# One batch ahead of the loop, a feed-forward as one centred product, and weights as a product with 0 and 1

## The edit

Only batch 0 is normalised and multiplied by `enc_q` ahead of the loop; batch 1's normalisation moves to GpSimd, and its transposes and products between the groups of the first two units. The key norms take the metric in the small matrix `MH` in place of a scaled copy `QM2` of all squared queries. The matrices of the setup move to GpSimd and ScalarE. Of the feed-forward, the residual is formed transposed (`X1T`), and one product with `CM` gives its centred rows and, from the centred and scaled feed-forward matrix, the unscaled result; ScalarE squares the first for the variance and scales the second, and TensorE adds it to the residual formed once more. GpSimd multiplies the exponential by 0 or 1 where it added 1024 to the exponent. The context of the last unit is divided, added to and multiplied on VectorE. The DMA layouts of `x` and `out` become one run per partition. The core of the diff:

```diff
-LEFT_OUT = 1024.0
+LEFT_OUT = -2.0 ** -30
@@ GpSimd
-                    g.tensor_tensor(Y[:, u % 2], Y[:, u % 2], U[:, u % 2], ALU.add).then_inc(exponent_ready, 1)
+                    g.tensor_tensor(frame, Y[:, u % 2], U[:, u % 2], ALU.mult).then_inc(weights_ready, 1)
...
-                if known(k, SUPERS):        # refined, scaled, gated
+                if known(k, LAST):
...
+                if i == 0:
+                    normed1(UNITS + 1)      # 2 and 3 follow; each two tensor_tensor of 128x512
@@ ScalarE
                     a.activation(U[:, u % 2], R[:, u % 2], ACT.Relu, bias=eps[:, 3:4],
-                                 scale=LEFT_OUT / -OUTSIDE).then_inc(left_out_ready, 1)
+                                 scale=1.0 / TAKEN).then_inc(left_out_ready, 1)
-                    a.activation(frame, Y[:, u % 2], ACT.Exp, scale=-1.0).then_inc(weights_ready, 1)
+                    a.activation(Y[:, u % 2], Y[:, u % 2], ACT.Exp, scale=-1.0).then_inc(decay_ready, 1)
...
-                    a.activation(X1[:], pA, ACT.Copy).then_inc(x1_copied, 1)
+                    a.activation(X1T[:], pX, ACT.Copy).then_inc(x1t_copied, 1)
...
+                    for c in range(2):
+                        ins = a.activation(squared[:, c], pZ[:, c, 0], ACT.Square, accum_out=sq2[:, c:c + 1])
...
-                        ins = a.activation(XN2[:, c], X1[:, c], ACT.Identity, bias=shift2[:, c:c + 1],
-                                           scale=rstd2[:, c:c + 1])
+                        ins = a.activation(ZR[:, c], pZ[:, c, 1], ACT.Copy, scale=rstd2[:, c:c + 1])
...
-                    a.activation(H2[:], pT, ACT.Identity, bias=mod[:, 3, b:b + 1],
-                                 scale=mod[:, 4, b:b + 1]).then_inc(h2_ready, 1)
@@ VectorE
-                        v.bn_stats(stats2[:, c], X1[:, c]).then_inc(stats2_found, 1)
...
-                    v.bn_aggr(mv2[:, 0], stats2[:, 0])
-                    v.bn_aggr(mv2[:, 1], stats2[:, 1]).then_inc(mv2_ready, 1)
...
+            def last_product():
+                dve.wait_ge(context_ready, SUPERS)
...
+                then(v.tensor_scalar(DEN[:], pD, 1e-8, None, ALU.add))
+                then(v.reciprocal(RD[:], DEN[:]))
+                then(v.tensor_tensor(CR[:], pC, RD[:], ALU.mult))
+                then(v.tensor_tensor(CG[:], CR[:], G[:], ALU.add))
+                need(dve, base_ready, LAST)
+                v.tensor_tensor(O[:].rearrange("p (s t) -> p s t", s=NS), CG[:].rearrange("p (s t) -> p s t", s=NS),
+                                streams(Q, column(LAST), SQ), ALU.mult).then_inc(last_o_ready, 1)
...
+            for w in range(UNITS):
+                strided(w)
+            moments1(4)
+            minus_abs(0)
+            moments1(5)
+            metric(0)
+            dve.wait_ge(metric_ready, 1)
+            first_expand()
+            moments1(6)
+            moments1(7)
@@ TensorE
-                        own = QM2[:, at:at + GQ + WINDOW]
+                        own = Q2[:, at:at + GQ + WINDOW]
...
-                        t.matmul(o[s * PQ:(s + 1) * PQ], co("minus_head"), spans, start=False, stop=False)
+                        t.matmul(o[s * PQ:(s + 1) * PQ], MH[:, i // SB], spans, start=False, stop=False)
...
-                    for s in range(NS):
-                        for e in range(2):
-                            for h in range(4):
-                                t.matmul(pD[h * PQ:(h + 1) * PQ, s * SQ:(s + 1) * SQ], ones[:, e, :],
-                                                WT[:, :, s, :, 2 * h + e], start=(e == 0), stop=(e == 1))
+                    for e in range(2):
+                        for h in range(4):
...
+                            t.matmul(pD[h * PQ:(h + 1) * PQ], ones[:, e, :], taken, start=(e == 0), stop=(e == 1))
...
+            def residual_t(k):
...
+                        t.matmul(pX[:, c * P:(c + 1) * P], X[:, 2 * k + c, :], ident, start=(c == 0), stop=False)
...
+                    t.matmul(pX, DEC[:, k // SB], O[:], start=False, stop=True).then_inc(x1t_ready, 1)
+            def centred(k):
...
+                        last = t.matmul(pZ[:, c].rearrange("p m d -> p (m d)"), X1T[:, c * P:(c + 1) * P],
+                                        CM[:, k // SB].rearrange("p m d -> p (m d)"), start=True, stop=True)
+            def base(k):
...
+                    t.matmul(pY, ident, X[:, 2 * k:2 * k + 2, :], start=True, stop=False)
+                    t.matmul(pY, co("row0")[0:1, :], ROW[:, b:b + 1].to_broadcast([1, 2, D]), start=False, stop=False)
...
+                        last = t.matmul(pY[:, c], O[:, c * P:(c + 1) * P], DEC[:, b], start=False, stop=False)
+            def added(k):
...
+                    t.matmul(pY, ident, ZR[:], start=False, stop=True).then_inc(y_ready, 1)
...
             def body(i):
...
                 scores(i, 1)
...
                 weights_t(n - 1, 3)
                 context(i - 1)
+                centred(i - 2)
 
                 scores(i, 2)
...
-                normed_t(i - 2)
-                norms(i)
+                base(i - 2)
...
                 scores(i, 3)
-                feed_forward(i - 2)
                 weights_t(n + 1, 1)
+                need(pe, zr_ready, i - 1)
+                norms(i)
...
                 values(i)
-                attention(i - 1)
+                added(i - 2)
...
                 scores(i + 1, 0)
...
                 weights_t(n + 2, 2)
...
+                residual_t(i - 1)
```

More of the change, by code:

```diff
@@ L309, in store @@
                     need(sp, out_ready, k + 1)
-                    rows = out[k * TOK:(k + 1) * TOK, :]
-                    sp.dma_start(rows.rearrange("(c p) d -> p c d", p=P), OUT[:]).then_inc(stored, 16)
+                    sp.dma_start(out[:, 2 * k * D:2 * (k + 1) * D], OUT[:].rearrange("p c d -> p (c d)")).then_inc(stored, 16)
             run(store)
@@ L326, in squares, with pads @@
                 g.tensor_tensor(unit(Q2, w), unit(Q, w), unit(Q, w), ALU.mult).then_inc(q2_ready, 1)
[L327 to L332, removed]
+            def pads(b):
+                pool.wait_ge(h_ready, (b + 1) * UNITS)
+                pool.wait_ge(q2_ready, (b + 1) * UNITS)
+                last = b * TP + T
+                for arr in (HT, Q, Q2):
+                    g.tensor_copy(arr[:, last:last + PAD],
+                                  arr[:, last - 1:last].to_broadcast([P, PAD])).then_inc(padded, 1)
@@ new lines, in normed1 @@
+            def normed1(w):
+                tiles = slice(w * UT, (w + 1) * UT)
+                pool.wait_ge(stats1_ready, w + 1)
+                pool.wait_ge(rstd1_ready, UNITS + (w - UNITS) // 2 + 1)
+                need(pool, xt1_ready, w - UNITS + 1)
+                need(pool, xn1_ready, w)
+                g.tensor_tensor(XC1[:].rearrange("p (k d) -> p k d", k=UT), X[:, tiles, :],
+                                mv1[:, tiles, 0:1].to_broadcast([P, UT, D]), ALU.subtract).then_inc(xc1_ready, 1)
+                pool.wait_ge(xc1_ready, w - UNITS + 1)
+                g.tensor_tensor(XN1[:, w % UNITS].rearrange("p (k d) -> p k d", k=UT),
+                                XC1[:].rearrange("p (k d) -> p k d", k=UT),
+                                rstd1[:, tiles].rearrange("p (k e) -> p k e", e=1).to_broadcast([P, UT, D]),
+                                ALU.mult).then_inc(xn1_ready, 1)
@@ new lines, in decoder_parts @@
+            def decoder_parts():
+                pool.wait_ge(gates_ready, 1)
+                pool.wait_ge(weights_loaded[2], 16)
+                for b in range(B):
+                    g.tensor_tensor(DEC[:, b], we("decoder"), gates[:, 0, b], ALU.mult)
+                    g.tensor_tensor(FB[:, b], we("bias"), gates[:, 1, b], ALU.mult)
+                pool.wait_ge(ffs_copied, 1)
+                for b in range(B):
+                    g.tensor_tensor(FF[:, b], FFS[:], gates[:, 1, b], ALU.mult).then_inc(ff_ready, 1)
+                pool.wait_ge(mod_ready, 2)
+                for b in range(B):
+                    pool.wait_ge(ff_ready, b + 1)
+                    ins = g.tensor_tensor(FS[:, b], FF[:, b], mod[:, 4, b:b + 1].to_broadcast([P, D]), ALU.mult)
+                ins.then_inc(setup_done, 1)
@@ L421, in body @@
                 if i == 0:
-                    for w in range(AHEAD, B * UNITS):
-                        squares(w)
-                exponent(n, 0)
+                    normed1(UNITS + 1)
+                gate(i - 1)
+                weigh(n, 0)
                 distance(n + 1, 1)
+                hebbian(i - 1)
                 ahead(i, 1)
+                if i == 0:
+                    normed1(UNITS + 2)
+                if i == 1:
+                    squares(UNITS)
+                    squares(UNITS + 1)
@@ L438, in body @@
-                hebbian(i)
-            for w in range(AHEAD):
+                if i == 0:
+                    decoder_parts()
+                if i == 1:
+                    squares(UNITS + 2)
+                    squares(UNITS + 3)
```

(291 more changed lines are left out.)

353 lines of the change are left out of this document (164 added, 189 removed).

## The program it belongs to

```python
mod = (silu(c) @ wmod).reshape(2, 6, 1, 128)          # sa, ca, ga, sb, cb, gb
ga, gb = sign(ga) * max(|ga|, 0.25), sign(gb) * max(|gb|, 0.25)
h = layernorm(x) * (1 + ca) + sa
q, v = relu(h @ enc_q), relu(h @ enc_v)
sig = q.mean(time) + 0.5 * q[:, ::8].mean(time)
metric = softplus(base + 0.1 * (gelu(sig @ w1 + b1) @ w2 + b2))
# for each head and each position t, over the keys t-63 .. t:
dist = sqrt(sum((k - q_t) ** 2 * metric) + 1e-8)      # inf before the start
topd, loc = the 32 smallest of dist
infl = exp(-topd); infl = infl / (sum(infl) + 1e-8)
context = sum(infl * v[loc]) + (|q_t| > 0.2) * 0.1 * (q_t / |q_t|) @ (U @ V)
x = x + ga * ((q * context) @ decoder)
h = layernorm(x) * (1 + cb) + sb
x = x + gb * (real(ifft(fft(h) @ w)) + bias)
```

## Where the time went without the edit

| | before |
|---|---|
| time, median of 3 runs | 421.43 us (421.31 to 421.81) |
| the profiled execution's own time | 422.04 us |
| its span | 420.3 us |
| VectorE busy | 377.8 us (90%) |
| TensorE busy, granted clock | 296.4 us (71%), 0.885 |
| ScalarE, GpSimd busy | 276.3 us (66%), 256.2 us (61%) |
| 210 to 300 us: TensorE, VectorE, ScalarE, GpSimd busy | 66.9, 87.0, 63.2, 61.1 us of 90 |
| MATCH_REPLACE8 on `R`, on `S` | 154.9 us, 51.6 us |
| MAX8 on `R`, on `S` | 117.3 us, 39.1 us |
| aggregation of the second norm, L848 and L849 | 2.7 us, 2.4 us |

### One profiled run, no edit

One profiled execution on the slowest core, in us unless ns is written; L12 is line 12 of the kernel. 1 busy time (PEld: TensorE's weight loads), 2 busy tenths in 40 slices (PEclk: granted clock), 3 DMA queues, 4 the chain that ended last, 5 costly groups with the idle time before them and its releaser, 6 DMA issues.

```text
span 420.3 us, 16111 instructions
## 1 busy us (share of the span) xinstructions
PE 296.4 (71%) x5530; PEld 227.4 (54%) x5530; DVE 377.8 (90%) x3280; ACT 276.3 (66%) x729; POOL 256.2 (61%) x357
## 2 busy tenths in 40 slices
PE   3866656787876868685858687877768686858363
PEld 3523445565655656564737465656556565647253
DVE  4999999999989899999999999999999989999500
ACT  2684765676675768576767676776767586766632
POOL 2245456757675858575766757675758575856440
PEclk9989689689698989798988989898989898988786
DMA  8300000000000000000000000000000000000000
GB/s 267 78 0 3 2 2 3 2 3 16 4 13 3 15 5 14 2 10 8 4 15 2 15 3 16 4 15 2 15 5 15 2 15 2 12 7 2 15 15 12
DMA packets 9234, 6.75 MB, mean 16 GB/s; under 512 B 448, under 2 KB 8768, under 8 KB 9152
## 3 DMA queue, kind: packets, MB, share of 16 engines
q1 hardware_dynamic: 8576, 4.20, 3.6%
q10 hardware_dynamic: 576, 1.52, 1.0%
HBM read 3.62 MB, written 2.10 MB: 14 GB/s over the span
## 4 chain that ended last, share of the span: by engine, by line
PE 38%; DVE 27%; ACT 21%; POOL 7%; issue 6%; DMA 1%; POOLq 0%; ACTq 0%; DVEq 0%
DVE R L834 12%; PE bank L1026 8%; PE bank L1032 7%; PE bank L1012 7%; DVE top L829 7%; ACT U L546 5%; POOL Y L356 3%; PE bank L1072 3%; ACT WT L563 2%; ACT Y L540 2%; PE bank L969 2%; PE bank L1074 2%; PE bank L1073 2%; ACT H L631 2%; DVE stats L843 2%
## 5 line engine op out<-in xcount | busy, mean ns | idle before, releaser
L834 DVE MATCH_REPLACE8 R<-top,R 128x67 f32<-128x67 f32 x768 | 154.9, 215 | 0.0
L829 DVE MAX8 top<-R 128x8 f32<-128x67 f32 x768 | 117.3, 216 | 0.0
L356 POOL TENSOR_TENSOR Y<-Y,U 128x268 f32<-128x268 f32 x64 | 48.2, 753 | 89.5 <-ACT U L546 89.5
L1012 PE MATMUL bank<-CO,W 128*128 128x128 f32 x256 | 46.3, 309 | 53.3 <-ACT W L557 53.3
L343 POOL TENSOR_TENSOR A<-Q,HM 128x512 f32<-128x512 f32 x64 | 68.6, 1072 | 3.6 <-DVE HM L734 3.6
L1012 PEld LDWEIGHTS bank<-CO,W 128*128 128x128 f32 x256 | 30.6, 153 | 59.8 <-ACT W L557 57.0
L834 DVE MATCH_VALUE_LOAD R<-top,R 128x8 f32 x768 | 61.7, 80 | 0.0
L563 ACT ACTIVATE WT<-bank 128x512 f32<-128x512 f32 x64 | 38.2, 597 | 33.1 <-PE bank L1012 31.3
L557 ACT ACTIVATE W<-Y 128x268 f32<-128x268 f32 x64 | 27.4, 428 | 39.5 <-POOL Y L356 39.5
L834 DVE MATCH_REPLACE8 R<-first,S 128x67 f32<-128x67 f32 x256 | 51.6, 215 | 0.0
L546 ACT ACTIVATE U<-R,eps 128x268 f32<-128x268 f32 x64 | 33.6, 525 | 25.6 <-DVE R L834 24.8
(11 more groups left out here) (129 smaller groups left out, 617.8 us busy)
## 6 DMA issues: line engine op xcount, KB each, us to landing
X<-x SPq DMA_DIRECT2D x8, 256.0 KB, 7.6
out<-OUT SPq DMA_DIRECT2D x16, 128.0 KB, 1.8
CO<-consts ACTq DMA_DIRECT2D x1, 537.5 KB, 6.7
WE<-weights ACTq DMA_DIRECT2D x1, 449.0 KB, 4.4
WE<-weights ACTq DMA_DIRECT2D x1, 433.5 KB, 7.3
CO<-consts ACTq DMA_DIRECT2D x1, 64.0 KB, 5.2
```

The lines of the kernel that those rows point to most:

```text
L356: g.tensor_tensor(Y[:, u % 2], Y[:, u % 2], U[:, u % 2], ALU.add).then_inc(exponent_ready, 1)
L829: v.max(found[:, k], src[:, u % 2, k]).then_inc(top8_found, 1)
L834: v.match_replace(R[:, u % 2, k], found[:, k], src[:, u % 2, k], TAKEN).then_inc(marked if r < ROUNDS - 1 else group_taken, 1)
L1012: last = t.transpose(pW[u % 2][:, k], W[:, u * GB + k], ident)
```

## Timing with the edit

The edit saved 1.8% of the run time.

The changed kernel takes 414.32 us (median of 4 runs, 412.98 to 415.40), the kernel before beside it 421.62 us: a ratio of 0.982 with a 95% interval of 0.980 to 0.984. That is faster, but by 7.3 us where 33 us were forecast.

The account below looks back on a forecast made before the run. The prediction took VectorE's selection to bound the loop: 27 us ahead, 340 us loop and 17.5 us tail, plus 2.3 us after the last copy and 1.1 us from span to time, give 388 us, range 381 to 398 us.

Parts of the forecast that it names:

- VectorE is the bound: In the loop: VectorE's selection of 32 out of 64 runs without a gap except 27.3 us in 16 stops for statistics.
- 25.3 us of statistics and waits: In the loop, leaving VectorE: 12.4 us of stops, 7.8 us of statistics and 5.1 us of aggregation lines.
- gave 3 back: First rounds of the loop: 3 us of score waits, as TensorE and GpSimd now also prepare batch 1.
- The named danger: Loop: more TensorE columns before scores; if its clock falls, VectorE waits 2 us per unit, ending at 421 us; slower: 0.03.
- The loop's 340 us: From first MAX8 to the last group's mark: 362.7 us less 25.3 us, plus 3 us for score waits.
- Ahead of the loop: Before the first MAX8: half of VectorE's 11.5 us normalisation and other setup leave the path; 27 us, from 33.2.
- The tail: From the last mark to the last copy's end: 17.5 us, from 22.1, with faster context scaling and fewer steps.
- The five VectorE operations: In the tail: operations of about 0.4 us each scale the last context in 2 us, replacing ScalarE and GpSimd.
- From span to time: Outside the profiled span: 1.1 us added to get from span to measured time.

## Review

### Why the prediction was wrong

**The main cause of the measured outcome.** In the changed kernel the time of a loop unit is set by a ring of waits, a chain that closes on itself once per unit, and VectorE is not in it: ScalarE's marks, GpSimd's product with them, TensorE's transposes, ScalarE's copy and next exponentials, and once per unit TensorE's context, each engine in its own order. The change took VectorE's statistics out of the loop and put new work on that ring; a unit took 22.39 us before and 22.51 after, and the loop 362.7 and 364.3 us, from the first MAX8 to the end of the last selection. With a quarter of VectorE's selection (84 us) left out of the changed kernel, the time stayed at 414.7 us. With the centred product put behind the transposes of the first group's weights, and three ScalarE instructions put ahead of the denominators, the same work took 393.5 us. What the change gained, 7.3 us, it gained ahead of the loop (6.8 us) and behind it (2.6 us), less 1.6 us in the loop.

**The step that failed: "VectorE is the bound" in the loop, so that its 25.3 us of statistics and waits come off.** From the first MAX8 to the start of the last group's marks the forecast took 25.3 us off 362.7 and gave 3 back, which makes 340; that stretch took 366.7 us (26.4 to 393.1). VectorE was 90% busy and stopped only for its statistics, but this is also how an engine looks that is released by a path just slower than itself. The sign was there: those stops were waits for ScalarE, once in each unit, and the chain of waits before ran through ScalarE, TensorE and GpSimd for most of the unit. Of that chain VectorE holds, in one unit, only the 4.6 us from the statistics to the next marks (start us, us, what):

```profile
203.03 0.59 PE bank L1012 x4
...
211.70 0.35 ACT X L608
...
212.08 0.49 DVE stats L843 x2
...
216.66 0.53 ACT U L546
```

The kernel before with a quarter of the selection left out took 399.8 us, 22 us less for 84 us of work, and 21.18 us a unit. So unloading VectorE alone could bring about 1.2 us a unit, and the ring of the changed kernel is longer by 1.4 us than what holds the kernel before there: without that quarter the changed kernel takes 22.59 us a unit. The two are not the same path; the one of the kernel before runs mostly through GpSimd.

**What stands on the ring of the changed kernel.** The centred product stands between the context and the first group's transposes (1.06 us); moving it behind them alone gave 12 us (402.1 us). The norm's squares, logarithm and exponential stand on ScalarE between that group's copy and the next group's marks; the trace shows them on the ring (1.1 us), but they were not moved by themselves. The logarithm and two exponentials of the next group stand there too; moved alone they gave 16 us (398.4 us). Of these, the logarithm and one exponential stood behind that copy before the change as well, and whether moving them would have helped the kernel before was not run. How the 1.4 us between 21.18 and 22.59 us divides among the change's parts is not shown.

**The named danger, more TensorE columns ahead of the scores,** was near and still not the mechanism. The centred product behind the scores, but ahead of the transposes, left the time at 414.9 us, and behind both it was 402.1. The product costs time by what waits for the transposes. The clock did not fall either: its mean went from 0.885 to 0.924.

**The loop's 340 us** would have been nearly right without the ring: with both moves the same stretch takes 346.5 us (26.5 to 373.0), the whole 393.5 us, inside the range given for the change. What is over lies in the first four units, 93.5 us where the selection alone takes 83.8: VectorE waits there 3.2 us for the queries of batch 1 and 1.6 us for scores, and has 5.4 us of setup work.

**Ahead of the loop** the serial chain of queries, metric and first scores was sized well: the first MAX8 was put at 27 us and starts at 26.4.

**The tail,** from the start of the last group's marks to the last copy's end, was put at 17.5 us and took 17.3 (393.1 to 410.3), in part by luck. The five VectorE operations that scale the last context were put at 2 us and took 3.6 (400.3 to 403.9), by a reciprocal of 1.75 us. But the last chain runs past them, over the feed-forward of the unit before the last, which the forecast did not name: its centred product, norm, sum and copy take 4.2 us (400.2 to 404.4), and only then comes the residual of the last unit, with 5.9 us to the end. The marks themselves start late by the ring: 2.4 us after the selection, where before it was 0.02 us.

**From span to time** the forecast added 1.1 us, the median time less the span of another execution. Within one execution it is 1.74 us before the change (422.04 less 420.3) and 1.75 after (414.25 less 412.5).

The Trainium skill, in "Perfetto Trace Analysis", section "Identifying the Most-Contended Engine", takes the engine of highest occupancy as the bottleneck, to be optimised first. Here the measurement differs: VectorE was highest (90% and 88%), and a quarter of its selection was worth 22 us of 84 before the change and nothing after it. The Trainium skill, in "PSUM — Partial Sum Buffer", section "Engine vs sequencer instructions", says that ScalarE, VectorE and GpSimd take their queues strictly in order; the move within ScalarE's order, worth 16 us, agrees.

### What to carry to other kernels

Before work is taken off the busiest engine, follow the chain of waits for one period of the loop and see whether that engine is in it, and how long the next ring is without it: with the engine's work cut by a quarter, a run shows that at once. If the period closes through other engines, what counts is which instructions stand between two links of the ring in each engine's own order; here a move of three instructions into a gap gave 16 us on top of the change, which itself gave 7.3. New work belongs behind the link that the ring waits for, not merely behind the result that the busy engine waits for.

### What the runs showed of the hardware that was not expected

A RECIPROCAL of 128x256 in float32 took VectorE 1754 ns where an addition or product of the same shape took 424 ns. Each ScalarE square with a running sum (272 ns for 128x128) is followed by an ACTIVATION_READ_ACCUMULATOR of 205 ns, 32 of them; the records overlap, and from the start of one square to that of the next behind it were 0.25 us (201.08 and 201.33 us). A product of one row (1x256, L1195) took TensorE 426 ns in the mean, no less than a product of 128 rows with as many columns (380 ns).
